# A patch embedding on TensorE: fp32 products in place of split fp32r products

## The chip, the cores and the metric

The kernel runs on one core of a Trainium2 chip. The metric is the device time of one execution in microseconds. A core has five engines with a program each: TensorE (PE in the profile; its weight loads are PEld), VectorE (DVE), ScalarE (ACT), GpSimd (POOL) and SyncE (SP, which here only issues transfers). They run side by side and meet only through semaphores. SBUF is the working memory of 128 partitions; PSUM holds what PE writes.

## The reference

A small vision transformer on 64 images of 96 x 96 x 3. The part that the change touches is the first line, the embedding of patches; the rest is told in a sentence each.

```python
patches = inputs.reshape(b, h // p, p, w // p, p, c)          # p = 16
patches = jnp.transpose(patches, (0, 1, 3, 2, 4, 5)).reshape(b, -1, p * p * c)
h = jnp.einsum('bnf,fh->bnh', patches, W)                     # 2304 tokens x 768 -> 256, fp32
h = h + attn(layernorm(h))    # 16 heads, latent of 72, causal, softmax, output projection
h = h + ffn(layernorm(h))     # quantised activations, ternary weights, square(relu(g)) * u
```

The attention takes scores of each head's query against one shared latent of 72; the feed-forward part quantises its input to 8 bits per row and its three weights to three values.

## The kernel before

The 2304 tokens are 18 tiles of 128. The program is written engine by engine, without a scheduler; the order of each engine is the order of its code, and every dependence is a semaphore that is waited for by its count. It has three stages. The change lies in the first (lines 112 to 443), which embeds the tokens, normalises them for the attention and prepares the attention's weights. All engines meet at its end, before line 446.

A tile t passes these steps. SP loads the pixels (`xr`). POOL copies those of the tile into the order of its 768 features (`xo`, line 226). PE transposes the tile in six pieces of 128 x 128 into two PSUM banks (`x_transposes`, line 404), so that features lie on partitions. The fp32 values are then split into two fp32r parts: ScalarE copies the transposed tile out of PSUM into `xT_hi` (`x_high`, line 254), and VectorE subtracts it from PSUM into `xT_lo` (`x_low`, line 301). The token weights are split once in the same way (`tokw_hi`, line 246, and `tokw_lo`, line 295). PE multiplies (line 419): six chunks of 128 features, for each of them three products, high by high, low by high, high by low, so 18 matmuls with 256 columns that add up in one PSUM bank. ScalarE copies the result to `h` (line 261), VectorE takes mean and variance (lines 368 and 372), ScalarE the root (268), VectorE its reciprocal (377), VectorE (tiles 0 to 7, line 382) or POOL (tiles 8 to 17, line 239) writes the normalised `xn`. PE transposes that in two pieces (434); ScalarE and VectorE keep it as fp16 parts `xnT_hi` (272) and `xnT_lo` (387).

The loop `for s in STEPS` staggers this. In step s PE multiplies tile s, transposes tile s+2 and then the normalised tile s-2. ScalarE keeps `h` of tile s-1, then `x_high` of tile s+1, then the root of tile s-1 and `xnT_hi` of tile s-3. VectorE follows the same pattern. POOL reorders tile s+3 and normalises tile s-1. Some steps hold more: in steps 8 to 11 VectorE looks for the largest weights (`ranges`, lines 305 to 324); after the products of step 11 and the transposes PE turns these maxima (line 439), which waits for the last of them and for `xnT_lo` of tile 8; in step 13 it spreads a power of two (443). From step 15 on ScalarE writes four parts of `wq_hi` (277) and VectorE those of `wq_lo` (351), one a step.

The second stage is attention, which begins with fp16 products at line 633; the third is the feed-forward part.

Of the kernel before, what the change touches and what calls it, by code (L numbers as in the profile page):

```python
# [5 lines left out]
ALU = mybir.AluOpType  # L6
ACT = mybir.ActivationFunctionType
AX = mybir.AxisListType
F32 = mybir.dt.float32
F32R = mybir.dt.float32r  # L10
# [4 lines left out]
P = 128  # L15
# [12 lines left out]
C = 256  # L28
# [11 lines left out]
FC = F // P  # L40
# [20 lines left out]
def vit_tower(nc, x, consts, tok_w, lat_w, lat_b, wd_w, wd_b, out_w, out_b, w_gate, w_up, w_down, out):  # L61
# [3 lines left out]
    with ExitStack() as whole:  # L65
        def sb(name, shape, dt, stack=whole):
            return stack.enter_context(nc.sbuf_tensor(name, shape, dt))

        def sem(name):
            return whole.enter_context(nc.semaphore(name))  # L70
# [41 lines left out]
        with ExitStack() as one:  # L112
            xr = sb("xr", [P, 2, PATCH, GRID, RUN], F32, one)
            xo = sb("xo", [P, 2, F], F32, one)
            xT_hi = sb("xT_hi", [P, 2, FC, P], F32R, one)
            xT_lo = sb("xT_lo", [P, 2, FC, P], F32R, one)
            tokw = sb("tokw", [P, FC, C], F32, one)
            tokw_hi = sb("tokw_hi", [P, FC, C], F32R, one)
            tokw_lo = sb("tokw_lo", [P, FC, C], F32R, one)
            wd = sb("wd", [P, KC, H, L], F32, one)  # L120
            lat = sb("lat", [P, KC, L], F32, one)
            most = sb("most", [P, 5], F32, one)
# [17 lines left out]
            attn_w_in = sem("attn_w_in")  # L140
            memsets = sem("memsets")
            ident_cast = sem("ident_cast")
            tokw_hi_done = sem("tokw_hi_done")
            tokw_split = sem("tokw_split")
            x_transposed = sem("x_transposed")
            x_hi = sem("x_hi")
            x_split = sem("x_split")
            embedded = sem("embedded")
            h_kept = sem("h_kept")
            stats_done = sem("stats_done")  # L150
# [90 lines left out]
            @block.scalar  # L241
            def _(act):
                act.dma_start(ident[:, :], consts[:, 0:P]).then_inc(consts_in, 16)
                act.dma_start(mask[:, :], consts[:, P:P + 68]).then_inc(mask_in, 16)
                act.wait_ge(tokw_in, 16)
                nc.scalar.copy(tokw_hi[:, :, :], tokw[:, :, :]).then_inc(tokw_hi_done, 1)
                act.wait_ge(memsets, 2)

                def x_high(t):
                    u = t % 2  # L250
                    act.wait_ge(x_transposed, t + 1)
                    if t >= 2:
                        act.wait_ge(embedded, t - 1)
                    nc.scalar.copy(xT_hi[:, u, :, :].rearrange("p (a c) t -> p a (c t)", a=2), ps[:, 2 * u:2 * u + 2, 0:3 * P]).then_inc(x_hi, 1)

                x_high(0)
                for s in STEPS:
                    t = s - 1
                    if tile_in(t):
                        act.wait_ge(embedded, t + 1)  # L260
                        nc.scalar.copy(tile_of(t), ps[:, 4 + t % 2, 0:C]).then_inc(h_kept, 1)
                    if tile_in(s + 1):
                        x_high(s + 1)
                    if tile_in(t):
                        act.wait_ge(mv_done, t + 1)
                        if t >= 2:
                            act.wait_ge(rstd_done, t - 1)
                        nc.scalar.activation(std[:, t % 2:t % 2 + 1], mv[:, t % 2, 1:2], ACT.Sqrt, bias=eps[:, 0:1]).then_inc(std_done, 1)
                    t = s - 3
                    if tile_in(t):  # L270
                        act.wait_ge(xn_transposed, t + 1)
                        nc.scalar.copy(kept(xnT_hi, t), ps[:, 6 + t % 2, 0:C].rearrange("p (k t) -> p k t", k=KC)).then_inc(xn_hi, 1)
                    n = s - 15
                    if 0 <= n < W_PARTS:
                        act.wait_ge(prep, 16)
                        kc, m, src = wd_part(n)
                        nc.scalar.activation(wq_hi[:, kc].rearrange("p c l h -> p (c l) h")[:, m, :], src,
                                             ACT.Identity, scale=shrink[:, 0:1]).then_inc(w_hi_done, 1)
                    if n == W_PARTS:
                        nc.scalar.activation(lat_hi[:, :, :].rearrange("p k (l c) -> p k l c", l=8), lat[:, :, :].rearrange("p k (c l) -> p k l c", l=8),  # L280
                                             ACT.Identity, scale=shrink[:, 1:2]).then_inc(w_hi_done, 1)

            @block.vector
            def _(dve):
# [6 lines left out]
                dve.wait_ge(consts_in, 16)  # L291
                dve.tensor_copy(ident16[:, :], ident[:, :]).then_inc(ident_cast, 1)
                dve.tensor_copy(identb[:, :], ident[:, :]).then_inc(ident_cast, 1)
                dve.wait_ge(tokw_hi_done, 1)
                dve.tensor_tensor(tokw_lo[:, :, :], tokw[:, :, :], tokw_hi[:, :, :].bitcast(F32), ALU.subtract).then_inc(tokw_split, 1)
                dve.wait_ge(memsets, 4)

                def x_low(t):
                    u = t % 2
                    dve.wait_ge(x_hi, t + 1)  # L300
                    dve.tensor_tensor(xT_lo[:, u, :, :].rearrange("p (a c) t -> p a (c t)", a=2), ps[:, 2 * u:2 * u + 2, 0:3 * P],
                                      xT_hi[:, u, :, :].bitcast(F32).rearrange("p (a c) t -> p a (c t)", a=2), ALU.subtract).then_inc(x_split, 1)

                def largest(dst, src, axes):
                    dve.tensor_reduce(dst, src, axes, ALU.max, apply_absolute_value=True).then_inc(prep, 1)
# [53 lines left out]
                                                       op0=ALU.mult, op1=ALU.subtract)  # L359
                    ins.then_inc(w_split, 1)  # L360

                x_low(0)
                for s in STEPS:
                    t = s - 1
                    if tile_in(t):
# [5 lines left out]
                            dve.wait_ge(normed, t - 1)  # L371
                        dve.bn_aggr(mv[:, u, :], stats[:, u, :]).then_inc(mv_done, 1)
                    if tile_in(s + 1):
                        x_low(s + 1)
                    if tile_in(t):
                        dve.wait_ge(std_done, t + 1)
                        dve.reciprocal(rstd[:, u:u + 1], std[:, u:u + 1]).then_inc(rstd_done, 1)
# [16 lines left out]
            def _(pe):  # L394
                def x_transposes(t):
                    u = t % 2
                    if t >= 2:
                        pe.wait_ge(x_split, t - 1)
                    for c in range(FC):
                        if c == 0 and t == 0:  # L400
                            pe.wait_ge(x_half_ordered, 1)
                        elif c == (FC // 2 if t == 0 else 0):
                            pe.wait_ge(x_ordered, t + 1)
                        mm = pe.transpose(ps[:, 2 * u + c // 3, (c % 3) * P:(c % 3 + 1) * P], xo[:, u, c * P:(c + 1) * P], ident[:, :])  # L404
                    mm.then_inc(x_transposed, 1)
# [1 line left out]
                pe.wait_ge(consts_in, 16)  # L407
                x_transposes(0)
                x_transposes(1)
                pe.wait_ge(tokw_split, 1)  # L410
                for s in STEPS:
                    if tile_in(s):
                        u = s % 2
                        pe.wait_ge(x_split, s + 1)
                        if s >= 2:
                            pe.wait_ge(h_kept, s - 1)
                        for c in range(FC):
                            for n, (a, wt) in enumerate(((xT_hi, tokw_hi), (xT_lo, tokw_hi), (xT_hi, tokw_lo))):
                                mm = pe.matmul(ps[:, 4 + u, 0:C], a[:, u, c, :], wt[:, c, :],  # L419
                                               start=(c == 0 and n == 0), stop=(c == FC - 1 and n == 2))  # L420
                        mm.then_inc(embedded, 1)
                    if tile_in(s + 2):
                        x_transposes(s + 2)
# [976 lines left out]
```

## Time and profile before

| | us |
|---|---|
| median of the timed runs | 466.09 |
| lowest and highest of them | 465.38, 467.3 |
| the profiled execution | 464.15 |
| its span in the trace | 461.8 |
| PE busy (share of the span) | 359.7 (78%) |
| VectorE busy | 314.2 (68%) |
| ScalarE busy | 255.2 (55%) |
| POOL busy | 206.2 (45%) |

The span is the time from the first to the last instruction in the trace; the profiled execution took 2.35 us more. The shares of busy time are means over the three stages, which have different limits, so for a change in the first stage they say little. The rows to read are those of the first 90 us.

### The profile page before, as it was taken

Reading aid. Unit: us, or ns where it says so; the run is one execution under the profiler, and the core shown is the slowest. Engines: PE = TensorE matmul, PEld = TensorE weight load, DVE = VectorE, ACT = ScalarE, POOL = GpSimd, SP = SyncE. Lnnn points to the kernel's source line nnn. Section 1 sums busy time; section 2 is a strip of 40 time slices with the busy share of each in tenths; the row PEclk is TensorE's granted clock in tenths of the full one; section 3 lists DMA queues with packets and bytes.
Section 4 is the critical chain, followed back from the end, with each engine's and each line's share of the span. In section 5 each row is a group of like instructions: output and inputs, shape, how many; then the busy total and the mean of one; then the engine's idle time right before and its main releaser. Section 6 shows DMA issues by size and latency. Waiting matters only on the chain. (4 is left out here: it accounts for less than half of the span.)

```text
span 461.8 us, 9162 instructions
## 1 busy us (share of the span) xinstructions
PE 359.7 (78%) x3281; PEld 259.1 (56%) x3281; DVE 314.2 (68%) x731; ACT 255.2 (55%) x434; POOL 206.2 (45%) x221
## 2 busy tenths in 40 slices
PE   0799795877888897997997979868965666677784
PEld 0799794553747575584673855735743334444442
DVE  2278977557757949649466496447563789998792
ACT  2365456418474637435355364358703468878785
POOL 1776973205031605206034052083012878888573
PEclk9999999778696899798898897979878599999899
DMA  8944000213043241412412314452300000000011
GB/s 308 311 100 186 1 1 0 67 53 106 16 122 120 79 143 51 121 61 79 151 38 83 110 51 133 151 208 77 116 0 1 0 0 11 32 29 23 23 36 57
DMA packets 33408, 37.57 MB, mean 81 GB/s; under 512 B 7776, under 2 KB 32608, under 8 KB 32864
## 3 DMA queue, kind: packets, MB, share of 16 engines
q1 hardware_dynamic: 33088, 37.05, 25.3%
q8 instruction: 19, 0.31, 0.3%
q10 hardware_dynamic: 288, 0.10, 0.2%
q14 instruction: 13, 0.11, 0.1%
HBM read 13.55 MB, written 2.36 MB: 34 GB/s over the span
## 5 line engine op out<-in xcount | busy, mean ns | idle before, releaser
L1068 POOL TENSOR_TENSOR e<-s,top 128x64 f32<-128x64 f32 (+4 forms) x40 | 22.5, 595 | 129.1 <-DVE top L953 129.1
L803 ACT ACTIVATE qp<-ps,qbias 128x288 f16<-128x288 f32 x72 | 36.0, 503 | 27.4 <-PE ps L633 27.0
L723 PE MATMUL ps<-z_hi,ow_hi 128*128 128x288 f16 x144 | 46.9, 326 | 4.8 <-DVE z_lo L1002 4.8
L633 PE MATMUL ps<-xnT_hi,wq_hi 128*128 128x288 f16 (+1 forms) x144 | 45.5, 316 | 3.7 <-PEq L112 2.0
L723 PE MATMUL ps<-z_lo,ow_hi 128*128 128x288 f16 x144 | 46.8, 325 | 0.0
L723 PE MATMUL ps<-z_hi,ow_lo 128*128 128x288 f16 x144 | 46.5, 323 | 0.0
L633 PE MATMUL ps<-xnT_lo,wq_hi 128*128 128x288 f16 (+1 forms) x144 | 45.0, 313 | 0.0
L910 DVE SCALAR_TENSOR_TENSOR qp<-ps,qbias,qp 128x288 f16<-128x288 f32 x72 | 35.9, 502 | 13.3 <-ACT qp L803 12.9
L695 PE MATMUL ps<-aT,v 108*72 108x512 f16 x64 | 27.9, 439 | 21.8 <-DVE aT L969 14.7
L633 PE MATMUL ps<-xnT_hi,wq_lo 128*128 128x288 f16 (+1 forms) x144 | 44.8, 311 | 0.0
L825 ACT COPY y<-ps 72x512 f32<-72x512 f32 x64 | 36.5, 579 | 11.6 <-PE ps L697 11.1
L1237 POOL TENSOR_TENSOR square<-relu 128x1024 f32<-128x1024 f32 x18 | 34.1, 1895 | 18.6 <-ACT relu L1268 16.7
L226 POOL TENSOR_SCALAR xo<-xr 128x768 f32<-128x768 f32 x17 | 36.3, 2138 | 9.5 <-PE ps L404 9.5
L969 DVE COPY aT<-ps 108x1024 f16<-108x1024 f16 x24 | 16.4, 684 | 35.2 <-PE ps L677 35.1
L658 PE MATMUL ps<-kst,qt_memory 72*128 72x8 f16 (+3 forms) x768 | 33.0, 174 | 9.3 <-DVE qt_memory L924 9.3
L895 ACT ACTIVATE outT<-ps,obias,out_scale 128x288 f32<-128x288 f32 (+1 forms) x16 | 9.4, 589 | 52.8 <-PE ps L723 52.8
L658 PEld LDWEIGHTS ps<-kst,qt_memory 72*128 72x128 f16 x768 | 29.9, 99 | 14.9 <-issue 12.3
L1072 POOL TENSOR_TENSOR z_lo<-z,z_hi 128x1728 f16<-128x1728 f32 (+1 forms) x8 | 27.2, 3402 | 21.6 <-DVE z_hi L999 21.6
L1078 POOL TENSOR_TENSOR a<-e,rtotal 128x64 f32<-128x64 f32 (+4 forms) x40 | 23.9, 629 | 26.7 <-DVE rtotal L965 26.7
L999 DVE CAST z_hi<-z 128x864 f16<-128x864 f32 x24 | 30.7, 1294 | 3.6 <-DMA z<-y 3.6
L1172 PE MATMUL ps<-wuT,xqT 128*128 128x512 bf16 x72 | 19.2, 390 | 17.6 <-DVE act_h L1310 17.6
L419 PE MATMUL ps<-tokw_hi,xT_hi 128*128 128x256 f32 x108 | 32.8, 304 | 0.0
(168 smaller groups left out, 1017.8 us busy)
## 6 DMA issues: line engine op xcount, KB each, us to landing
qT_memory<-qp SPq DMA_DIRECT2D x72, 144.0 KB
z<-y SPq DMA_DIRECT2D x72, 144.0 KB
xr<-in_x_dram SPq DMA_DIRECT2D x2, 2304.0 KB, 11.8
xr<-in_x_dram SPq DMA_DIRECT2D x2, 1152.0 KB, 8.7
out_dram<-h SPq DMA_DIRECT2D x18, 128.0 KB, 1.7
wd<-in_L_attn_Wd_w_dram SPq DMA_DIRECT2D x2, 576.0 KB
z<-in_L_attn_out_w_dram SPq DMA_DIRECT2D x9, 128.0 KB
qT_memory<-in_L_ffn_w_gate_dram SPq DMA_DIRECT2D x1, 1024.0 KB, 5.3
```

What stands on the lines that cost most here:

```text
L226: pool.tensor_scalar(xo[:, u, :].rearrange("p (a r) -> p a r", r=RUN), xr[:, k % 2, :, w, :], 1.0, None, ALU.mult).then_inc(x_ordered, 1)
L419: mm = pe.matmul(ps[:, 4 + u, 0:C], a[:, u, c, :], wt[:, c, :], start=(c == 0 and n == 0), stop=(c == FC - 1 and n == 2))
L633: mm = pe.matmul(ps[0:m, Q_BANKS[c % 3], 0:GT], w, tokens, start=(n == 0), stop=(n == 3 * KC - 1))
L658: mm = pe.matmul(dst, rows, keys, start=(part == 0), stop=(part == 2))
L695: pe.matmul(ps[0:L, Y_BANKS[b], :].rearrange("p (h j t) -> p j h t", j=NJ, t=T8), v[:, i, :], aT[:, n, b * NJ * P:(b + 1) * NJ * P], start ...
L723: mm = pe.matmul(ps[:, m, 0:GT], w[:, c, m * P:(m + 1) * P], zz[:, c, :], start=(n == 0), stop=(n == 3 * LC - 1))
L803: nc.scalar.activation(qp[:, c, 0, :].rearrange("p (r w) -> p r w", w=GRID), by_row(ps[:, Q_BANKS[c % 3], 0:GT]), ACT.Identity, bias=qbias ...
L825: nc.scalar.copy(y[:, :, i * TOK:i * TOK + NJ * T8], ps[0:L, Y_BANKS[i % 2], :].rearrange("p (h t) -> p h t", h=H)).then_inc(y_kept, 1)
L910: dve.scalar_tensor_tensor(out=qp[:, c, 1, :].rearrange("p (r w) -> p r w", w=GRID), in0=by_row(ps[:, Q_BANKS[c % 3], 0:GT]), scalar=qbias ...
L999: dve.tensor_copy(z_hi[:, part, :], z[:, part, :]).then_inc(z_hi_done, 1)
L1072: pool.tensor_tensor(z_lo[:, z_dve(g):LC, :], z[:, z_dve(g):LC, :], z_hi[:, z_dve(g):LC, :], ALU.subtract).then_inc(z_lo_pool, 1)
L1237: pool.tensor_tensor(square[:, s % 2, :], relu[:, s % 2, :], relu[:, s % 2, :], ALU.mult).then_inc(square_done, 1)
```

## The change

Both splits are dropped. The token weights are used as they were loaded, in fp32, and the transposed tile leaves PSUM as it is, in fp32: ScalarE copies the first bank (three of the six chunks), VectorE the second. Both wait for the transposes alone, where VectorE's subtraction waited for ScalarE's copy. PE waits for both halves and multiplies each chunk once, with fp32 operands on both sides. Its arithmetic is then fp32 rather than a sum of three fp32r products.

```diff
-            xT_hi = sb("xT_hi", [P, 2, FC, P], F32R, one)
-            xT_lo = sb("xT_lo", [P, 2, FC, P], F32R, one)
+            xT = sb("xT", [P, 2, FC, P], F32, one)
...
-                act.wait_ge(tokw_in, 16)
-                nc.scalar.copy(tokw_hi[:, :, :], tokw[:, :, :]).then_inc(tokw_hi_done, 1)
                 act.wait_ge(memsets, 2)
 
-                def x_high(t):
+                def x_keep(t):
                     u = t % 2
                     act.wait_ge(x_transposed, t + 1)
                     if t >= 2:
                         act.wait_ge(embedded, t - 1)
-                    nc.scalar.copy(xT_hi[:, u, :, :].rearrange("p (a c) t -> p a (c t)", a=2), ps[:, 2 * u:2 * u + 2, 0:3 * P]).then_inc(x_hi, 1)
+                    nc.scalar.copy(xT[:, u, 0:3, :].rearrange("p c t -> p (c t)"), ps[:, 2 * u, 0:3 * P]).then_inc(x_kept_act, 1)
...
-                dve.wait_ge(tokw_hi_done, 1)
-                dve.tensor_tensor(tokw_lo[:, :, :], tokw[:, :, :], tokw_hi[:, :, :].bitcast(F32), ALU.subtract).then_inc(tokw_split, 1)
                 dve.wait_ge(memsets, 4)
 
-                def x_low(t):
+                def x_keep(t):
                     u = t % 2
-                    dve.wait_ge(x_hi, t + 1)
-                    dve.tensor_tensor(xT_lo[:, u, :, :].rearrange("p (a c) t -> p a (c t)", a=2), ps[:, 2 * u:2 * u + 2, 0:3 * P],
-                                      xT_hi[:, u, :, :].bitcast(F32).rearrange("p (a c) t -> p a (c t)", a=2), ALU.subtract).then_inc(x_split, 1)
+                    dve.wait_ge(x_transposed, t + 1)
+                    if t >= 2:
+                        dve.wait_ge(embedded, t - 1)
+                    dve.tensor_copy(xT[:, u, 3:FC, :].rearrange("p c t -> p (c t)"), ps[:, 2 * u + 1, 0:3 * P]).then_inc(x_kept_dve, 1)
...
                     if t >= 2:
-                        pe.wait_ge(x_split, t - 1)
+                        pe.wait_ge(x_kept_act, t - 1)
+                        pe.wait_ge(x_kept_dve, t - 1)
...
-                pe.wait_ge(tokw_split, 1)
+                pe.wait_ge(tokw_in, 16)
                 for s in STEPS:
                     if tile_in(s):
                         u = s % 2
-                        pe.wait_ge(x_split, s + 1)
+                        pe.wait_ge(x_kept_act, s + 1)
+                        pe.wait_ge(x_kept_dve, s + 1)
                         if s >= 2:
                             pe.wait_ge(h_kept, s - 1)
                         for c in range(FC):
-                            for n, (a, wt) in enumerate(((xT_hi, tokw_hi), (xT_lo, tokw_hi), (xT_hi, tokw_lo))):
-                                mm = pe.matmul(ps[:, 4 + u, 0:C], a[:, u, c, :], wt[:, c, :],
-                                               start=(c == 0 and n == 0), stop=(c == FC - 1 and n == 2))
+                            mm = pe.matmul(ps[:, 4 + u, 0:C], xT[:, u, c, :], tokw[:, c, :], start=(c == 0), stop=(c == FC - 1))
                         mm.then_inc(embedded, 1)
```

In the new kernel the products stand at line 412, the transposes of x at 397, those of the normalised tile at 426, ScalarE's copy at 247 and VectorE's at 294; the turn of the maxima is at line 431.

On PE, in a middle step of the stage, before: the last three products of a tile, the transposes of x and of the normalised tile, and the first of the next tile's products.

```order
L419 MATMUL ps<-tokw_hi,xT_hi 128x256
L419 MATMUL ps<-tokw_hi,xT_lo 128x256
L419 MATMUL ps<-tokw_lo,xT_hi 128x256
L404 MATMUL ps<-ident,xo 128x128 x6
L434 MATMUL ps<-ident,xn 128x128 x2
L419 MATMUL ps<-tokw_hi,xT_hi 128x256
L419 MATMUL ps<-tokw_hi,xT_lo 128x256
L419 MATMUL ps<-tokw_lo,xT_hi 128x256
```

And now, two such steps:

```order
L412 MATMUL ps<-tokw,xT 128x256 x6
L397 MATMUL ps<-ident,xo 128x128 x6
L426 MATMUL ps<-ident,xn 128x128 x2
L412 MATMUL ps<-tokw,xT 128x256 x6
L397 MATMUL ps<-ident,xo 128x128 x6
L426 MATMUL ps<-ident,xn 128x128 x2
```

Nothing changes places; a group of six stands where a group of eighteen stood.

On VectorE, in step 11, whose last operation PE waits for at line 439, before:

```order
L368 BN_STATS stats<-h 128x6
L372 BN_AGGR mv<-stats 128x2
L301 TENSOR_TENSOR xT_lo<-ps,xT_hi 128x768
L377 RECIPROCAL rstd<-std 128x1
L305 TENSOR_REDUCE most<-z 128x1
L323 TENSOR_TENSOR most<-most 128x1
L324 SCALAR_TENSOR_TENSOR most<-bias_most,most 128x2
L387 TENSOR_TENSOR xnT_lo<-ps,xnT_hi 128x2x128
```

And now:

```order
L360 BN_STATS stats<-h 128x6
L364 BN_AGGR mv<-stats 128x2
L294 COPY xT<-ps 128x384
L369 RECIPROCAL rstd<-std 128x1
L297 TENSOR_REDUCE most<-z 128x1
L315 TENSOR_TENSOR most<-most 128x1
L316 SCALAR_TENSOR_TENSOR most<-bias_most,most 128x2
L379 TENSOR_TENSOR xnT_lo<-ps,xnT_hi 128x2x128
```

The copy of 384 elements stands at the place of the subtraction of 768, and the rest is as it was.

## Rows read from the trace of the kernel before

**Rows 1.** Busy time by stretch: us, busy us and instructions per engine, clock, DMA, GB/s.
```profile
16.20:20.20 4.00, 4.00 (x20) 4.00 (x19) 0.96 (x1) 0.80 (x1) 2.96 (x2) 1.00 1.24 240
26.90:54.30 27.40, 27.40 (x237) 27.23 (x235) 23.62 (x58) 14.97 (x37) 21.63 (x12) 1.00 0.29 96
54.30:56.80 2.50, 0.07 (x1) 0.01 (x1) 2.47 (x5) 0.68 (x1) 2.50 (x2) 1.00 0.00 0
63.20:74.60 11.40, 11.40 (x95) 11.09 (x94) 8.89 (x24) 7.25 (x14) 6.02 (x5) 1.00 0.00 0
74.60:83.10 8.50, 1.13 (x4) 0.49 (x4) 5.62 (x14) 4.91 (x10) 2.44 (x2) 0.75 0.00 0
```

**Rows 2.** PE in time: start us, duration us, line, out and in, count.
```profile
47.17 0.28 PE L419 MATMUL ps<-tokw_lo,xT_hi 128*128 128x256 f32 x1
47.29 0.82 PE L404 MATMUL ps<-ident,xo 128*128 128x128 f32 x6
47.94 0.38 PE L434 MATMUL ps<-ident,xn 128*128 128x128 f32 x2
48.08 0.36 PE L419 MATMUL ps<-tokw_hi,xT_hi 128*128 128x256 f32 x1
```

**Rows 3.** ScalarE in time, the copies of tiles 9, 10 and 14 to h.
```profile
47.49 0.37 ACT L261 COPY h<-ps 128x256 f32<-128x256 f32 x1 [0.33 <-PE ps L419]
50.51 0.37 ACT L261 COPY h<-ps 128x256 f32<-128x256 f32 x1 [0.31 <-PE ps L419]
...
65.93 0.37 ACT L261 COPY h<-ps 128x256 f32<-128x256 f32 x1 [1.62 <-PE ps L419]
```

**Rows 4.** Waits of PE: total us, times, longest us.
```profile
PE ps L439 <- DVE xnT_lo L387: 2.5, 1, 2.5
```

**Rows 5.** VectorE in time, its step 11.
```profile
52.48 0.41 DVE L368 BATCH_NORM_STATS2 stats<-h 128x6 f32<-128x256 f32 x1
...
53.93 1.47 DVE L305 TENSOR_REDUCE most<-z 128x1 f32<-128x1280 f32 x1
55.43 0.84 DVE L323 TENSOR_TENSOR most<-most 128x1 f32<-128x1 f32 x1
...
56.27 0.41 DVE L387 TENSOR_TENSOR xnT_lo<-ps,xnT_hi 128x256 f16<-128x256 f32 x1
```

**Rows 6.** ScalarE and VectorE in time, the first and last operation of the ring.
```profile
67.73 1.42 ACT L277 ACTIVATE wq_hi<-wd,shrink 128x576 f16<-128x576 f32 x1
...
82.39 0.42 DVE L387 TENSOR_TENSOR xnT_lo<-ps,xnT_hi 128x256 f16<-128x256 f32 x1
```

**Rows 7.** PE in time, and line 740 by itself (duration ns min/median/max): one fp32 product.
```profile
324.00 0.36 PE L740 MATMUL ps<-sums,ones 128*128 128x3 f32 x2 [1.31 <-ACT y L830]
...
L740 PE MATMUL ps<-sums,ones x2: 243/248/252, 324.0 to 324.1; 128*128 128x3 f32 x2
```

**Rows 8.** PE in time, fp16 transposes and what follows.
```profile
123.47 0.61 PE L677 MATMUL ps<-ident,ap 128*108 128x128 f16 x8
123.92 0.38 PE L695 MATMUL ps<-aT,v 108*72 108x512 f16 x1
```

**Rows 9.** Lines 254 and 301 by themselves: duration ns min/median/max, first and last start.
```profile
L254 ACT CAST xT_hi<-ps x18: 799/800/803, 13.9 to 69.6; 128x768 fp32r<-128x768 f32 x18
L301 DVE TENSOR_TENSOR xT_lo<-ps,xT_hi x18: 924/957/958, 14.8 to 71.0; 128x768 fp32r<-128x768 f32 x18
```

**Rows 10.** VectorE in time, the split of the token weights.
```profile
7.44 1.76 DVE L295 TENSOR_TENSOR tokw_lo<-tokw,tokw_hi 128x1536 fp32r<-128x1536 f32 x1 [3.36 <-ACT tokw_hi L246]
```

**Rows 11.** POOL by line, first 95 us: busy us, mean ns, idle before.
```profile
L226 POOL TENSOR_SCALAR xo<-xr 128x768 f32<-128x768 f32 x17 | 36.3, 2138 | 9.5 <-PE ps L404 9.5
L239 POOL TENSOR_SCALAR xn<-h,mv,rstd 128x256 f32<-128x256 f32 x10 | 12.3, 1229 | 9.7 <-DVE rstd L377 9.7
```

**Rows 12.** Busy time by stretch, at the end of the stage (columns as rows 1).
```profile
79.00:83.10 4.10, 0.69 (x2) 0.29 (x2) 2.92 (x7) 2.45 (x5) 1.22 (x1) 0.50 0.00 0
83.10:85.70 2.60, 2.56 (x11) 1.60 (x12) 0.39 (x1) 0.50 (x1) 2.27 (x1) 0.50 0.03 9
```

More of the change, by code:

```diff
@@ L114, in vit_tower @@
             xo = sb("xo", [P, 2, F], F32, one)
-            xT_hi = sb("xT_hi", [P, 2, FC, P], F32R, one)
-            xT_lo = sb("xT_lo", [P, 2, FC, P], F32R, one)
+            xT = sb("xT", [P, 2, FC, P], F32, one)
             tokw = sb("tokw", [P, FC, C], F32, one)
-            tokw_hi = sb("tokw_hi", [P, FC, C], F32R, one)
-            tokw_lo = sb("tokw_lo", [P, FC, C], F32R, one)
             wd = sb("wd", [P, KC, H, L], F32, one)
@@ L142, in vit_tower @@
             ident_cast = sem("ident_cast")
-            tokw_hi_done = sem("tokw_hi_done")
-            tokw_split = sem("tokw_split")
             x_transposed = sem("x_transposed")
-            x_hi = sem("x_hi")
-            x_split = sem("x_split")
+            x_kept_act = sem("x_kept_act")
+            x_kept_dve = sem("x_kept_dve")
             embedded = sem("embedded")
@@ L253, in x_high @@
                         act.wait_ge(embedded, t - 1)
-                    nc.scalar.copy(xT_hi[:, u, :, :].rearrange("p (a c) t -> p a (c t)", a=2), ps[:, 2 * u:2 * u + 2, 0:3 * P]).then_inc(x_hi, 1)
-                x_high(0)
+                    nc.scalar.copy(xT[:, u, 0:3, :].rearrange("p c t -> p (c t)"), ps[:, 2 * u, 0:3 * P]).then_inc(x_kept_act, 1)
+                x_keep(0)
                 for s in STEPS:
@@ L262, in _ @@
                     if tile_in(s + 1):
-                        x_high(s + 1)
+                        x_keep(s + 1)
                     if tile_in(t):
@@ L360, in weights_low @@
                     ins.then_inc(w_split, 1)
-                x_low(0)
+                x_keep(0)
                 for s in STEPS:
@@ L373, in _ @@
                     if tile_in(s + 1):
-                        x_low(s + 1)
+                        x_keep(s + 1)
                     if tile_in(t):
```

## The prediction

> **What bounds the kernel now.** I read the busy times by stretch first, then the order of PE in time, then the waits of PE, then VectorE and ScalarE around the places where PE stands still. The change touches only the embedding stage, which ends near 83 us of a 461.8 us span. In the rows by stretch the reader is to see that PE is busy for all of 26.9 to 54.3, stands from 54.3 to 56.8, is busy again until 74.6, and is nearly idle from there to 83.1, where VectorE and ScalarE are busy [rows 1]. So three things follow each other.
>
> First, PE sets the pace. From the three-part row of one step: eighteen products, then six transposes of the next-but-one tile (47.29 to 47.94, 0.65 us), then two of the normalised tile (47.94 to 48.08, and a gap of about 0.1 ahead of the next product, 0.24 together), and the next product at 48.08 [rows 2]. ScalarE takes the finished tiles at 47.49 and 50.51 [rows 3], so a step is 3.02 us, and the eighteen products are 3.02 - 0.65 - 0.24 = 2.13 us, 0.118 us each. The weight loads lie under them.
>
> Second, at 56.8 PE has waited 2.5 us for VectorE [rows 4]: the transpose of the weight ranges (line 439) needs the last range and `xnT_lo` of tile 8, and VectorE is late by then. Its step there runs from 52.48 to 56.68 (56.27 and 0.41), 4.2 us of work without a break, the range reductions of lines 305 and 323 among it [rows 5].
>
> Third, the end is a ring between ScalarE (`wq_hi`) and VectorE (`wq_lo`): it starts at 67.73, takes four rounds of some 3.7 us, and the last `xnT_lo` ends at 82.39 + 0.42 = 82.8 [rows 6]. PE has no part in its pace, only in when it starts: its first `wq_hi` stands behind the copy of tile 14 at 65.93 [rows 3].
>
> **The change, part by part.** *The products (the main term).* Six fp32 products replace eighteen fp32r ones. Every fp32 product that is no transpose appears in the trace as two matmul records with two weight loads: the one at line 740 shows x2, of 0.36 us in all, 0.248 each [rows 7]. So a tile gets 12 records, not 6. No row shows a 256-column record of this kind, so I bound it. From below: the two records of line 740 have 3 columns and follow at 0.36 - 0.25 = 0.11 us, which a weight load sets; and 256 columns at one per cycle are the 0.118 us of now. From above: a weight load that nothing hides, 0.11 + 0.213 = 0.33 us. Between them, the nearest rows of true fp32 data are the transposes: six with 128 columns start within 0.65 us, 0.108 each [rows 2], where eight fp16 ones with 128 columns take 123.47 to 123.92, 0.056 each [rows 8]. An fp32 column thus costs twice an fp16 one, 0.84 ns; 256 columns are 0.216 us. I take this value: it is the row with the same data type, and its weight load (0.11) lies under the 0.216. A tile's products are 12 x 0.216 = 2.59 us, against 2.13: +0.46 us.
>
> The Trainium skill bears on this in two places that pull apart. "FP8 and Floating Point Precision", section "TensorE Precision Notes", says that true fp32 takes four passes through the array; four passes of 256 columns at 2.4 GHz are, by estimate, 0.427 us a product and 2.56 us a tile, the rise that I forecast. "Perfetto Trace Analysis", section "Engine Utilization", halves the array's output rate for its fp32 low/high kind; read as a rate for the whole product it gives an estimate of 0.213 us a product and 1.28 us a tile, and the kernel would be faster (first rival). No run so far shows which.
>
> *Through tile 11.* Tile 0 is embedded from 16.2 to 20.2 at 0.21 us a product, the 1.2 GHz step, though the row prints a granted clock of 1.00 [rows 1]; this speed ends about when the tile does, and nothing ahead of it moves. After: in those 4.0 us pass 9.4 records of 0.427, the other 2.6 take 0.56: +0.6; the transposes behind it then run at full speed, -0.3. Tiles 1 to 11: 11 x 0.46 = +5.1. PE reaches the range transpose +5.4 later, at 54.25 + 5.4 = 59.6.
>
> *The stall.* VectorE's 768-element subtraction (0.957) becomes a 384-element copy out of PSUM; ScalarE's 768-element copy (0.800) a 384-element one [rows 9]. Bounds for VectorE's: half of 0.957, and the line through 0.957 for 768 and 0.41 for 256 elements [rows 5], so 0.48 to 0.55; for ScalarE's half of 0.800, and the line through 0.800 and the 0.37 of its 256-element copy [rows 3], so 0.40 to 0.48. I take the upper ends, 0.54 and 0.48, since they hold the fixed part. VectorE's step at tile 10 becomes 4.2 - 0.4 = 3.8 us, and since PE now gives it 3.48 us a step it carries no backlog in. Tile 10 is out at 50.51 + 0.3 + 10 x 0.46 = 55.4; VectorE starts 0.4 later and ends at 59.6 or 59.8. PE's wait of 2.5 us is nearly gone: -2.4. What is late next is PE itself. Sum there: +3.0.
>
> *Tiles 12 to 14 and the ring.* 3 x 0.46 = +1.4, so tile 14 leaves PE 4.4 later. ScalarE's shorter copy ahead of the first `wq_hi` gives 0.3 back. The ring then starts 4.1 later. Tiles 15 to 17 come every 3.48 us against 3.7 of the ring, so they stay hidden, as now.
>
> *What costs nothing.* The two operations that split the token weights end at 7.44 + 1.76 = 9.2 us [rows 10], under the load of x; PE starts its first product at 16.2, behind POOL's reordering and its own transposes. The copies of a tile now run side by side instead of one behind the other; they are needed a step later, so what this saves (about 0.9 us a tile) stays in slack. Two waits replace one on PE; behind them stands everything of PE, but both were met a step ago. The reorder (2.138) and POOL's normalising (1.229) are 3.37 us a step [rows 11], just under the new 3.48. The DMA queues are not touched.
>
> *After the stage.* All engines meet at its end. PE's clock is at half by 79.0, 4.5 us after the last dense work, and is still at half until 85.7 [rows 12], some eleven products of the next stage. After the change the idle gap is about 6.5 us instead of 8.5, so this repeats. Everything else shifts rigidly.
>
> Sum: 0.6 - 0.3 + 5.1 - 2.4 + 1.4 - 0.3 = +4.1 us. The profiled execution took 464.15 us (span 461.8 and 2.35 around it), which gives 468.2; it lies 1.9 below the median of the timed runs, 466.09, from which I predict 466.09 + 4.1 = **470.2 us**.
>
> **Rivals.**
> - *Full-rate passes, faster.* The two records stream one column per cycle, 0.118 each: a tile's products take 1.42 us. For it: it is what the fp32r rows do with the same bytes. Against it: the fp32 transposes at 0.108 for 128 columns. Tile 0 gains 1.4 and tiles 1 to 8 0.71 each, -7.1; then POOL's 3.37 us a step is the bound to tile 14: six steps, 20.2 us against 21.4 between the copies of tiles 8 and 14, -1.2; the ring starts 0.3 sooner. -8.6, 457.5 us.
> - *Mixed, faster.* One record at 0.216 and one at 0.118: 2.0 us a tile, -0.13. Over fourteen tiles -1.8, and VectorE's shorter step cuts the stall by about 1.5: -3.3 with the 0.3, 462.8 us. Nothing in the rows speaks for unequal halves.
> - *Weight loads exposed, much slower.* 0.33 a record is 3.97 us a tile, +1.84; PE then outlasts the ring too: 18 x 1.84 = 33, less the 2.4 and about 5 us of ring: +26, 492 us. Against it: loads of fp32 transposes and of fp32r products lie under matmuls throughout [rows 1].
> - *No change within 0.5%.* The passes cost what I say, but the clock survives the shorter gap (eleven products at 0.24 instead of 0.12, -1.3), and VectorE's earlier finish takes another 0.5 from the ring: +2.3, 468.4 us. For it: the gap shrinks; against it: it stays longer than the 4.5 us after which the clock fell.
>
> **Chances.** My forecast 0.78, full rate 0.08, mixed 0.04, exposed loads 0.03, no change 0.07. A measurement of this kernel tells about 0.5%, 2.3 us, from no change. Faster is the first two rivals, 0.12; same 0.08 with a rest of the forecast's low tail; slower 0.80. The range: the record between 0.20 and 0.23 us moves the fourteen tiles by -2.7 and +2.4 us, so 467.0 to 472.8; it leaves out the fast and the very slow cases.
>
> **What will show it.** In the new profile line 412 should have 216 matmul records, not 108, starting 0.216 us apart, a PE step of 3.48 us between the copies of h, a wait ahead of line 431's transpose under 0.5 us, no wait of PE for either copy of x, and the stage's end near 86.9 us. Records 0.12 us apart would make the forecast wrong in sign; a remaining stall, or a ring that lengthens because ScalarE and VectorE read PSUM at once, would make it wrong in size.

## The result, and the profile after

The changed kernel takes 470.08 us (median; 468.23 to 471.11), the one before 465.98 us in the same series. The ratio is 1.0101 with a 95% interval of 1.0051 to 1.0151: about 4 us slower, as forecast in sign and, in the sum, in size (470.2). The parts of the sum came out otherwise than I had them: the embedding stage ends at 85.15 us, where I had 86.9, and the rest of the loss lies behind it.

| | before | after |
|---|---|---|
| profiled execution, its span | 464.15, 461.8 | 468.23, 466.2 |
| a step of the embedding in the middle | 3.02 | 3.465 |
| wait of PE for the maxima | 2.5 | 0 |
| end of the embedding stage (last `xnT_lo`) | 82.81 | 85.15 |
| first product of the attention | 83.14 | 85.48 |
| from there to its first and its last output | 83.4, 266.8 | 85.6, 268.9 |
| from its last output to the end of the span | 111.9 | 111.8 |

The new products by line (page of the changed kernel: count, busy us, mean ns, idle before), and PE in time at two places, where x12 counts the records of six products:

```profile
L412 PE MATMUL ps<-tokw,xT 128*128 128x256 f32 x216 | 50.8, 386 | 0.0
```

```profile
16.18 3.88 PE L412 MATMUL ps<-tokw,xT 128*128 128x256 f32 x12
19.90 0.82 PE L397 MATMUL ps<-ident,xo 128*128 128x128 f32 x6
20.56 2.76 PE L412 MATMUL ps<-tokw,xT 128*128 128x256 f32 x12
...
51.53 2.76 PE L412 MATMUL ps<-tokw,xT 128*128 128x256 f32 x12
54.12 0.82 PE L397 MATMUL ps<-ident,xo 128*128 128x128 f32 x6
54.78 0.38 PE L426 MATMUL ps<-ident,xn 128*128 128x128 f32 x2
55.00 2.76 PE L412 MATMUL ps<-tokw,xT 128*128 128x256 f32 x12
57.59 0.82 PE L397 MATMUL ps<-ident,xo 128*128 128x128 f32 x6
58.24 0.38 PE L426 MATMUL ps<-ident,xn 128*128 128x128 f32 x2
58.46 0.27 PE L431 MATMUL ps<-ident,most 128*3 128x128 f32 x1
```

108 products are 216 records. Twelve of them take from 51.53 to 54.12, 2.59 us, 0.216 each, and a step is 55.00 - 51.53 = 3.47 us. These rows answer to [rows 2]. The turn of the maxima starts at 58.46 straight behind the transposes; the wait of [rows 4] is gone. VectorE's step 11, which answers to [rows 5], is done at 57.71 + 0.41 = 58.12, before PE comes:

```profile
54.73 0.43 DVE L360 BATCH_NORM_STATS2 stats<-h 128x6 f32<-128x256 f32 x1 [0.32 <-ACT h L254]
...
55.29 0.54 DVE L294 COPY xT<-ps 128x384 f32<-128x384 f32 x1
...
57.32 0.40 DVE L315 TENSOR_TENSOR most<-most 128x1 f32<-128x1 f32 x1
...
57.71 0.41 DVE L379 TENSOR_TENSOR xnT_lo<-ps,xnT_hi 128x256 f16<-128x256 f32 x1
```

It now even waits for `h` at its start (0.32), so it carries no backlog. Its step takes 58.12 - 54.73 = 3.39 us instead of 4.2: about 0.4 of that is the shorter copy, and 0.44 is the maximum of two columns (line 315), 0.40 us where line 323 took 0.84 in [rows 5]; the edit does not touch that operation. The ring answers to [rows 6], from 70.34 to 85.15 (ScalarE and VectorE in time):

```profile
70.34 1.35 ACT L270 ACTIVATE wq_hi<-wd,shrink 128x576 f16<-128x576 f32 x1
...
84.73 0.42 DVE L379 TENSOR_TENSOR xnT_lo<-ps,xnT_hi 128x256 f16<-128x256 f32 x1
```

At the attention's start the clock is at half again, for longer than in [rows 12] (busy time by stretch, same columns):

```profile
83.00:85.40 2.40, 0.23 (x2) 0.00 (x0) 2.15 (x5) 0.68 (x2) 0.00 (x0) 0.56 0.00 0
85.40:90.00 4.60, 4.52 (x20) 2.79 (x21) 1.03 (x2) 1.01 (x3) 3.34 (x1) 0.50 0.06 12
```

The clock is at half until 90.1, 4.6 us into the attention, instead of 2.6 us.

### The profile page after: what moved, and what is told of

It reads as the page before. It is cut to its first block and busy times, and to the rows that moved or that the text cites. A ratio compares the mean times of both kernels' runs of the same rounds, so it can differ in the third digit from the quotient of the medians.

```text
span 466.2 us, 8952 instructions
## 1 busy us (share of the span) xinstructions
PE 367.3 (79%) x3164; PEld 262.0 (56%) x3173; DVE 305.0 (65%) x730; ACT 248.3 (53%) x433; POOL 205.8 (44%) x221
## 5 line engine op out<-in xcount | busy, mean ns | idle before, releaser
L412 PE MATMUL ps<-tokw,xT 128*128 128x256 f32 x216 | 50.8, 386 | 0.0
L625 PE MATMUL ps<-xnT_hi,wq_hi 128*128 128x288 f16 (+1 forms) x144 | 46.5, 323 | 4.1 <-PEq L112 2.2
L625 PE MATMUL ps<-xnT_lo,wq_hi 128*128 128x288 f16 (+1 forms) x144 | 46.5, 323 | 0.0
L625 PE MATMUL ps<-xnT_hi,wq_lo 128*128 128x288 f16 (+1 forms) x144 | 46.3, 322 | 0.0
L412 PEld LDWEIGHTS ps<-tokw,xT 128*128 128x128 f32 x216 | 40.5, 195 | 5.0
L650 PEld LDWEIGHTS ps<-kst,qt_memory 72*128 72x128 f16 x768 | 29.9, 99 | 14.8 <-issue 12.2
```

The lines of the kernel that those rows point to most:

```text
L412: mm = pe.matmul(ps[:, 4 + u, 0:C], xT[:, u, c, :], tokw[:, c, :], start=(c == 0), stop=(c == FC - 1))
L625: mm = pe.matmul(ps[0:m, Q_BANKS[c % 3], 0:GT], w, tokens, start=(n == 0), stop=(n == 3 * KC - 1))
L650: mm = pe.matmul(dst, rows, keys, start=(part == 0), stop=(part == 2))
```

## Experiments

The theory after the result: the change makes every PE step 0.45 us longer and takes the 2.5 us stall away, which leaves +2.3 us in the stage; the other 2 us come behind it, from where the clock stands when the attention starts and from chance. Rivals: the attention is slower by the change in some other way; the stall would have gone by the longer PE steps alone; the record's price is not the stream of its columns.

A time from one series is compared with the kernel before in the same series. Each kernel below also has one trace. "Stage end" is the end of the last `xnT_lo` in it; the load of x lets PE start between 10.06 and 10.74 us, which moves all of a trace.

### Both kernels a second time

No edit.

> The kernel before, unchanged, as a second look. The question: the stage of the embedding became 2.3 us longer with the change, the whole kernel 4.4 us in the two profiles; is the rest the change's or chance? If the attention's time is the same from execution to execution, it again lasts 166.6 - 83.1 = 83.5 us from its first product to its first outT, and 267 us to the last. If it wanders with the places at which TensorE's clock falls and rises, these lengths differ by 1 us or more from the first look, while the embedding stage ends at 82.8 within 0.3 us.

> The changed kernel, unchanged. Theory: every step of the embedding stage is set by TensorE at 3.465 us again, and the stage ends at 85.1 us, or later by up to 1 us if the clock rises later than at 18 us in tile 0. Rival (the surplus of 2 us in the attention belongs to the change): the attention again takes 2 us more than in the kernel before. If it is chance, it comes out within 1 us of it, and the ratio of the times tends to (464.15 + 2.3 to 3.3) / 464.15, 1.005 to 1.007.

The kernel before: ratio to itself 1.0024 (1.0000 to 1.0047), which is how far two series of one program can stand apart. The changed kernel: 469.48 us, ratio 1.0089 (1.0060 to 1.0118). Stage ends 84.10 and 84.79. So my expectation for the kernel before (82.8 within 0.3) missed: its stage was 1.3 us longer than in the first trace. The reason stands in its clock (busy time by stretch, kernel before, second trace):

```profile
53.90:56.60 2.70, 0.35 (x4) 0.11 (x2) 2.67 (x5) 0.80 (x1) 2.70 (x3) 0.95 0.00 0
...
57.90:61.20 3.30, 3.30 (x18) 3.30 (x17) 1.65 (x8) 0.37 (x1) 1.23 (x1) 0.50 0.02 5
61.20:63.80 2.60, 2.60 (x24) 2.60 (x23) 1.35 (x3) 1.35 (x4) 2.42 (x2) 0.95 0.00 0
```

PE stood from 53.9 to 56.6 for the maxima; 1.3 us after it went on, the granted clock fell to half, for 3.3 us, in which it passes 18 records where the next 2.6 us pass 24. The stall thus costs its 2.5 us and sometimes the clock behind it. In three traces with the stall (these two and one below) that happened twice; in ten of the eleven traces in which that wait is 0.3 us or less the clock stays up from 21 to 66 us, and in the eleventh, the one with one fp32r product a chunk, it fell at another wait of PE.

From the attention's first product to its first and last output: 85.1 and 268.6 us before (first trace 83.4 and 266.8), 87.2 and 268.5 after (85.6 and 268.9). To the first output it differs by 1.6 or 1.7 us between the two traces of either kernel; to the last output the second traces agree, and the 2.1 us of the first pair are gone.

### The two halves of the change

Products alone, with the old load on the two other engines (what VectorE writes is not used):

```diff
-nc.scalar.copy(xT[:, u, 0:3, :]..., ps[:, 2 * u, 0:3 * P]).then_inc(x_kept_act, 1)
+nc.scalar.copy(xT[:, u, :, :]..., ps[:, 2 * u:2 * u + 2, 0:3 * P]).then_inc(x_kept_act, 1)
...
-dve.wait_ge(x_transposed, t + 1)
-dve.tensor_copy(xT[:, u, 3:FC, :]..., ps[:, 2 * u + 1, 0:3 * P]).then_inc(x_kept_dve, 1)
+dve.wait_ge(x_kept_act, t + 1)
+dve.tensor_tensor(xT_lo[:, u, :, :]..., ps[:, 2 * u:2 * u + 2, 0:3 * P], xT[:, u, :, :]..., ALU.subtract).then_inc(x_kept_dve, 1)
```

> The fp32 products alone, with the old load on the two other engines: ScalarE copies all 768 elements, VectorE waits for it and subtracts 768 (its result is not used). Theory: step 3.465 us as in the changed kernel, but VectorE's step 11 is 0.4 us longer, so the wait ahead of the turn of the maxima is 0.5 to 1.0 us instead of none, the first part of wq_hi starts 0.3 us later beside that, and the stage ends at 86.0 to 86.5, 3.3 us or more later than before. Rival (the longer TensorE step alone hides VectorE): the wait is 0 and the stage ends at 85.4.

470.28 us, ratio 1.0104 (1.0072 to 1.0136); stage end 87.45. PE in time:

```profile
17.18 4.30 PE L412 MATMUL ps<-tokw,xT 128*128 128x256 f32 x12 [0.65 <-DVE xT_lo L293]
...
60.38 0.27 PE L431 MATMUL ps<-ident,most 128*3 128x128 f32 x1 [0.34 <-DVE xnT_lo L379]
```

VectorE in time, its maximum of two columns in step 11:

```profile
59.66 0.16 DVE L315 TENSOR_TENSOR most<-most 128x1 f32<-128x1 f32 x1
```

The stall is 0.3 us, less than I gave it (0.5 to 1.0). Of the 2.1 us that are gone, 0.7 is this maximum, 0.16 us instead of 0.84; the rest is left to the longer PE steps, under which VectorE has more time. The stage end is later than I gave it, by 1 us, because the first product waits for VectorE, 17.18 instead of 16.18. That has its own cause, told below under what I had not expected.

Copies alone, with eighteen fp32r products; each chunk is multiplied three times by the same values, so the output is not the reference's. ScalarE still rounds the token weights once, into `tokw_r`:

```diff
+xT = sb("xT", [P, 2, FC, P], F32R, one)
...
-for n, (a, wt) in enumerate(((xT_hi, tokw_hi), (xT_lo, tokw_hi), (xT_hi, tokw_lo))):
-    mm = pe.matmul(ps[:, 4 + u, 0:C], a[:, u, c, :], wt[:, c, :],
+for n in range(3):
+    mm = pe.matmul(ps[:, 4 + u, 0:C], xT[:, u, c, :], tokw_r[:, c, :],
```

> The shared copies alone: the transposed tile leaves PSUM as one fp32r tile, copied half by ScalarE and half by VectorE, and eighteen fp32r products follow as before, each chunk's product taken three times, so the output is not the reference's. Theory: the step stays 3.02 us up to tile 10, the wait for the maxima falls from 2.5 to 0.3 to 0.7 us, the ring starts 0.3 us sooner beside that, and the stage ends at 80.3 to 80.8, 2 to 2.5 us sooner than before. Rival (VectorE's copy costs as much as its subtraction, or both engines' reads of PSUM slow each other): no gain. With the first theory the change is products +4.5 to +5 and copies -2 to -2.5.

463.03 us (458.54 to 465.62), ratio 0.9900 (0.9856 to 0.9943); stage end 79.73, 3.1 us sooner than in the first trace before, where I expected 2 to 2.5. PE in time, and VectorE:

```profile
53.82 0.38 PE L432 MATMUL ps<-ident,xn 128*128 128x128 f32 x2
54.06 0.27 PE L437 MATMUL ps<-ident,most 128*3 128x128 f32 x1
```

```profile
53.34 0.16 DVE L319 TENSOR_TENSOR most<-most 128x1 f32<-128x1 f32 x1
...
53.49 0.42 DVE L383 TENSOR_TENSOR xnT_lo<-ps,xnT_hi 128x256 f16<-128x256 f32 x1
```

No wait at all is left: VectorE is done at 53.91, PE comes at 54.06. So each half of the change removes the stall nearly by itself, and the two gains don't add: the copies remove a wait that the longer PE steps hide anyway. By the medians, products +4.8 us, copies -2.4 us (by the ratio, 0.9900, it is -4.7; this kernel's times scatter most), both together +4.0 us, each against the same series of the kernel before. In both halves the maximum takes 0.16 us, so 0.7 us of either gain comes with it; why it is shorter there was not tested.

### What a record's time is made of

```diff
-for c in range(FC):
-    mm = pe.matmul(ps[:, 4 + u, 0:C], xT[:, u, c, :], tokw[:, c, :], start=(c == 0), stop=(c == FC - 1))
+for n in range(2):
+    for c in range(FC):
+        mm = pe.matmul(ps[:, 4 + u, n * P:(n + 1) * P], xT[:, u, c, :], tokw[:, c, n * P:(n + 1) * P],
+                       start=(c == 0), stop=(c == FC - 1))
```

> The changed kernel with every fp32 product cut into two of 128 columns, so 24 records a tile with half the columns each. It asks what a record's time is made of. Theory (an fp32 record streams at two cycles a column, with the weight load of 0.11 us beneath): records start 0.11 us apart, at the edge of the load, and a tile's products take 24 x 0.11 = 2.6 to 2.8 us, the step 3.5 to 3.7. Rival (the 0.216 us is a price per record, whatever its columns): 24 x 0.216 = 5.2 us a tile, a step of 6.1 us. Second rival (one cycle a column, the rest a fixed 0.11): 0.16 each, 3.9 us a tile.

471.51 us in the one run that was timed; it stands here for its trace. Stage end 87.48. PE in time:

```profile
49.86 2.84 PE L415 MATMUL ps<-tokw,xT 128*128 128x128 f32 x24
52.54 0.82 PE L397 MATMUL ps<-ident,xo 128*128 128x128 f32 x6
```

24 records in 52.54 - 49.86 = 2.68 us, 0.112 each, and a step of 3.55 us. With half the columns a record takes half the time: both rivals with a fixed part (0.216 and 0.16) fall. 0.112 is also the pace of the two records of line 740, which have 3 columns (0.11 in [rows 7]). So at 128 columns the stream takes no more than about what a record costs with hardly any columns, and at 256 it alone sets the 0.216.

### What bounds the stage when the products don't

```diff
-mm = pe.matmul(ps[:, 4 + u, 0:C], xT[:, u, c, :], tokw[:, c, :], start=(c == 0), stop=(c == FC - 1))
+mm = pe.matmul(ps[:, 4 + u, 0:C], xT[:, u, c, :], tokw_r[:, c, :], start=(c == 0), stop=(c == FC - 1))
```

(`xT` and `tokw_r` in fp32r.)

> The changed kernel with one fp32r product a chunk, 6 records of 0.118 us a tile; both operands are rounded to fp32r, so the output is less exact than the reference's. It shows what bounds the stage when TensorE's products do not. Theory: to tile 7 a step is 1.9 to 2.3 us, bound by POOL's reordering and TensorE's transposes, from tile 8 on 3.3 us (POOL reorders and normalises), the ring starts at 57 to 59 and the stage ends at 72 to 74 us, 9 to 11 us sooner than before. Rival (the ring or VectorE bounds it already): the end moves by less than 5 us.

456.4 us, ratio 0.9781 (0.9743 to 0.9820); stage end 72.75 + 0.42 = 73.17, in the range that I gave. POOL in time:

```profile
40.77 2.13 POOL L223 TENSOR_SCALAR xo<-xr 128x768 f32<-128x768 f32 x1 [4.90 <-DMA xr<-in_x_dram]
42.89 1.23 POOL L236 TENSOR_SCALAR xn<-h,mv,rstd 128x256 f32<-128x256 f32 x1
44.08 2.14 POOL L223 TENSOR_SCALAR xo<-xr 128x768 f32<-128x768 f32 x1
46.21 1.22 POOL L236 TENSOR_SCALAR xn<-h,mv,rstd 128x256 f32<-128x256 f32 x1
47.40 2.14 POOL L223 TENSOR_SCALAR xo<-xr 128x768 f32<-128x768 f32 x1
```

POOL then paces the stage at 47.40 - 44.08 = 3.32 us a tile, behind a wait of 4.9 us for the third block of x, which neither kernel of the pair meets. PE waits for POOL there for 2.8 us, and its clock is at half from 40.7 to 47.5. The first rival of the prediction (457.5 us) would have ended about here; it describes what a cheap product is worth.

### Keeping the clock over the handover

Extra products into an unused PSUM bank while PE waits at the end of the stage (shown for the kernel before; in the changed one 7 and 4 fp32 products):

```diff
+fill = {TILES: 16, TILES + 1: 24}.get(s, 0)
+if s == TILES:
+    pe.wait_ge(h_kept, TILES - 1)
+for n in range(fill):
+    pe.matmul(ps[:, 4, 0:C], xT_hi[:, 0, n % FC, :], tokw_hi[:, n % FC, :], start=True, stop=True)
...
                         mm.then_inc(xn_transposed, 1)
+                    if s == TILES + 1:
+                        for n in range(14):
+                            pe.matmul(ps[:, 4, 0:C], xT_hi[:, 0, n % FC, :], tokw_hi[:, n % FC, :], start=True, stop=True)
```

> The kernel before with 54 extra fp32r products of 256 columns on TensorE, into an unused PSUM bank, in its idle stretches behind the last tile (16, 24 and 14 of them). They cost nothing where TensorE waits anyway. Theory: the clock stays at 1.00 over the stage's end, and the attention's first products follow at 0.12 us instead of 0.24 for 2.6 to 4.2 us, so the stage ends as before (82.8, or 84.1 where the clock falls in the stall), and the attention is 1.3 to 2.1 us shorter: 464 to 465 us of median. Rival (the attention's start is bound by something else, or the clock falls later for it): its first outT comes 85 us after its first product as in the other looks, and the time stays within 1 us.

> The changed kernel with 11 extra fp32 products (22 records) at the same places (7 and 4). Theory: stage end 84.8 to 85.2 as in the two looks at the changed kernel, no cold start of the attention (4.4 us at half clock in both looks), so 2 us shorter than the changed kernel, 467 to 468 us of median. The difference to the kernel before with the same filling then shows what the change costs without the handover of the clock: by the stage's end 1.0 to 2.3 us. If it is 4 us or more, the loss is not in the stage's length.

The filled kernel before: 464.65 us, ratio 0.9981 (0.9952 to 1.0011), which is not to be told from no gain, stage end 83.49 (the clock fell behind the stall here too). The filled changed kernel: 465.9 us, ratio 1.0025 (0.9998 to 1.0052), stage end 85.38. Busy time by stretch of the latter:

```profile
83.00:85.70 2.70, 2.17 (x10) 1.62 (x11) 2.39 (x5) 0.91 (x3) 0.00 (x0) 1.00 0.00 0
85.70:90.00 4.30, 4.29 (x36) 3.43 (x36) 2.07 (x4) 2.41 (x5) 3.34 (x1) 1.00 0.12 31
```

The clock stays at 1.00, and 36 products pass in 4.3 us where 20 passed in 4.6. Because the changed kernel gained 3.0 us by the ratios (1.0089 to 1.0025) and 3.6 by the medians, more than the 2 us that I gave it, both were run side by side on one chip:

> The changed kernel a third time, beside its filled form on the same chip. The stage ends at 84.8 to 85.4. If the surplus over the stage's 1.0 to 2.3 us comes from the clock at the attention's start, this is 2 us or more slower than the filled form beside it, with a ratio of 1.008 to 1.010 to the kernel before. If it was chance of the earlier series, both have the same ratio within 0.3%.

> The filled form of the changed kernel (11 extra fp32 products in TensorE's idle stretches at the end of the stage). The clock theory gives a ratio of 1.002 to 1.004 again, 2 us or more below the changed kernel beside it. The rival, that the filling saves only the cold products of the attention's start (4.4 us at half clock, 18 products at 0.24 instead of 0.12 us, so 2.1 us), cannot be told from it below that, and gives 1.004 to 1.006.

468.81 us, ratio 1.0085 (1.0054 to 1.0115), against 466.3 us, ratio 1.0014 (0.9985 to 1.0043). Stage ends 85.93 and 85.25; the first is later than I gave it, with PE's start at 10.41 and 4.19 us for tile 0. It was no chance: in the changed kernel the filling is worth 0.7%, 3.3 us by the ratios (2.5 by the medians).

What the cold start costs can be read at the first copy of queries into `qt_memory` (lines 924 and 916 of the two kernels). The table has it for all fourteen traces, in us from the attention's first product; the spread search is the kernel of the next section.

| | clock at half until | first copy of queries | last output |
|---|---|---|---|
| before | 2.6, 4.1 | 13.1, 13.7 | 266.8, 268.6 |
| before, spread search | 4.1 | 13.7 | 268.5 |
| fp32 products alone | 4.0 | 13.8 | 268.5 |
| copies alone | 5.2 | 14.0 | 269.4 |
| one fp32r product a chunk | 4.7 | 14.1 | 269.3 |
| 128 columns a product | 4.5 | 14.1 | 269.2 |
| changed | 4.6, 4.3, 5.2 | 14.2, 14.1, 14.2 | 268.9, 268.5, 269.4 |
| filled: before, spread | not at half | 12.0, 12.2 | 267.2, 267.7 |
| filled: changed | not at half | 12.2, 11.8 | 262.1, 268.5 |

Against the filled forms the cold start costs 1.0 to 1.6 us before and 2.1 us after: +0.5 to +1.1 by the change. The fp32 products are not what lengthens it, since the copies alone have as much of it in a shorter stage. All six traces with the shared copies lie at 14.0 to 14.2, the four others without filling at 13.1 to 13.8; whether the copies are the cause was not tested. The table also shows that the 266.8 us of the first trace before is the exception: the nine other traces without filling lie between 268.5 and 269.4, with the change or without it. The filling gives the changed kernel 0.4 to 1.2 us more than its cold start. I have no row for that, and it stays open.

### A version that beats both

The stall can be removed in the kernel before without touching the products, by starting the search for the largest weights earlier:

```diff
-                    if s == 8:
+                    if s == 6:
                         dve.wait_ge(attn_w_in, 16 * (KC + 1 + LC + 2 + 8))
                         largest(most[:, 0:1], wd[:, 0].rearrange("p h l -> p (h l)"), AX.X)
-                    if s == 9:
+                    if s == 7:
                         largest(most[:, 3:4], wd[:, 1].rearrange("p h l -> p (h l)"), AX.X)
-                    if s == 10:
+                    if s == 8:
                         largest(most[:, 1:2], lat[:, :, :].rearrange("p k l -> p (k l)"), AX.X)
...
+                    if s == 9:
                         largest(most[:, 2:3], ow[:, 0:4, :], AX.XY)
-                    if s == 11:
+                    if s == 10:
                         largest(most[:, 4:5], ow[:, 4:LC, :], AX.XY)
+                    if s == 11:
```

> The kernel before, with VectorE's search for the largest weights spread over steps 6 to 11 instead of 8 to 11 (the same operations in the same order). Theory: the stall ahead of the turn of the maxima falls from 2.5 to about 1.1 us and everything behind it moves by that, the stage ends at 81.2 to 81.5; a clock that fell in the stall in one look (2.4 us of waiting, then 3.4 us at half speed) has less reason to. Rival (VectorE's backlog, not these operations, sets the stall): the stage ends at 82.8 or more, with TensorE waiting for VectorE in steps 6 to 10 as well.

462.52 us, ratio 0.9915 (0.9884 to 0.9946), stage end 79.76. Waits of PE:

```profile
PE ps L436 <- POOL xn L239: 5.3, 2, 3.1
PE ps L635 <- PEq L112: 2.0, 1, 2.0
PE ps L441 <- DVE xnT_lo L389: 0.2, 1, 0.2
```

VectorE in time, the maximum of two columns in its step 11:

```profile
53.05 0.14 DVE L325 TENSOR_TENSOR most<-most 128x1 f32<-128x1 f32 x1
```

0.2 us of the stall is left where I expected 1.1; 0.7 of the difference is this maximum, 0.14 us instead of 0.84. The gain of 3.4 us is above the stall's 2.5. That fits the clock, which fell behind the stall in two of three traces and in neither of the two with the spread search. With the filling on top:

> The kernel before with both: the search for the largest weights spread over steps 6 to 11, and 54 extra fp32r products at the end of the stage. Theory: the two gains add, stage end 79.8 as in the spread form, no cold start of the attention, so 1.3 to 2 us below the spread form: ratio 0.987 to 0.990, about 460.5 us, faster than both kernels. Rival (the attention's time wanders by more than the cold start is worth): ratio 0.991 to 0.993 as the spread form alone.

461.88 us, ratio 0.9921 (0.9890 to 0.9953), stage end 80.21 (PE's start at 10.74). The filled form is not to be told from the spread one, so the rival holds here: either is about 0.8% faster than the kernel before, and by the ratios about 1.7% faster than the changed one (0.9915 and 0.9921 against 1.0085 to 1.0101).

## Why the prediction was right, and where it was not

The sign and the sum were right; 4.1 us forecast, 4.1 us measured. The sum came out because an over-priced stage (+4.1 forecast, +2.3 measured) and a cost that I had put at nothing behind it (about 2 us) cancelled. That is luck. By its own steps:

- **The products.** 12 records a tile, 0.216 us each, 2.59 us a tile: right, and the choice of the fp32 transposes [rows 2] as the nearest row was what decided it. The experiment with 128 columns shows that it is the stream, 0.112. Of the two places in the Trainium skill the trace agrees with "FP8 and Floating Point Precision", section "TensorE Precision Notes" (four passes, by estimate 0.427 us a product; two records take 0.432). The halved rate in "Perfetto Trace Analysis", section "Engine Utilization", agrees too if it is read per record, each of which takes two cycles a column (0.216 us for 256 columns at 2.4 GHz); read for the whole product it is refuted by the same rows.
- **Through tile 11.** +5.4 forecast. Tiles 1 to 11 gave 37.90 - 33.13 = +4.8 instead of +5.1. The head was mis-sized: +0.3 forecast, -0.56 measured (tile 1 starts at 20.56 instead of 21.12). I had let the clock rise at the moment of the one trace. This term is about half of what the stage was over-priced by (0.9 of 1.8 us). The embedding of tile 0 took 3.38, 3.72 and 4.19 us in three traces of the changed kernel, and 3.99 and 3.98 in the kernel before and 3.27 in its filled form; the rise of the clock wanders, and more work in the tile does not show beside it.
- **The stall.** -2.4 forecast, -2.6 measured, and VectorE's copy 0.537 and ScalarE's 0.479 us as taken. VectorE's step took 3.39 us and not 3.8, because the maximum of line 315 took 0.40 instead of 0.84, which no step of mine had; with 0.84 VectorE would have ended at about 58.6, beside PE at 58.46. And what I wrote of it (VectorE's shorter step and PE's longer one together) hid that either nearly does it alone.
- **Tiles 12 to 14 and the ring.** +1.4 and -0.3 forecast; +1.24 and -0.26 measured. The ring itself was 0.27 us shorter, 14.81 instead of 15.08, which I had at nothing. In all, the stage became 2.3 us longer, not 4.1. Against the mean of three traces of the stage before (two of which lost the clock behind the stall) and five after, each counted from PE's first transpose, it is 75.07 - 73.18 = 1.9 us.
- **After the stage.** "Everything else shifts rigidly" is the step that failed. I saw that the clock would be at half again and took the cost for the same; it was 2.1 us instead of 1.0 to 1.6. The measured loss is 4.0 to 4.1 us, and 1.9 to 2.3 of it lie in the stage, so about half lies behind it. Of that half 0.5 to 1.1 us is the cold start. The rest is measured in the times and without a row, and its cause stays open; the first pair of traces, 2.1 us apart from the attention's first product to its last output, does not show it, since the second pair is equal there (268.6 and 268.5). The filling bears the split out: with it in both kernels, on one chip, the difference is 0.44% by the ratios (1.0025 against 0.9981), 2.0 us, and 1.3 us by the medians, instead of 0.85 to 1.0%. The intervals of these two ratios overlap, so 2.0 us is its size only roughly.
- **What costs nothing.** POOL's steps, the side-by-side copies and the two waits of PE cost nothing, as said: PE waits for neither copy. But with the cast of the token weights ScalarE's table was loaded early, see below.
- **No change within 0.5%** said that the clock survives the gap. It did not: it fell at about 83.3, 4.8 us after the last product of tile 17, with two pairs of short transposes on PE in between.

## What to carry to other kernels

On an engine that is the bound, count the records of a form in the trace and not the lines of the program: with 256 columns an fp32 product is two records of 0.216 us and an fp32r product one of 0.118, so six of the former (2.59 us) cost more than eighteen of the latter (2.13 us). When a change both lengthens the pacing engine's steps and shortens another's, price the wait between them once, because either of the two hides it; here the copies gave 2.4 us by themselves and 0.8 us beside the fp32 products (469.48 against 470.28). And a wait of PE can be worth more than its length where the clock may fall behind it: moving the reductions one or two steps earlier gained 3.4 us for a 2.5 us stall.

## What I had not expected of the hardware

The clock fell after a stall of 2.4 us in which PE was otherwise dense, in two of three traces: 1.3 and 0.2 us after it went on, for 3.3 and 3.4 us. At the start of the program the granted clock reads 1.00 while the products of [rows 1] pass at half speed, so there the spacing of records tells the clock and the column does not.

ScalarE loads its table ahead of its first operation, and the edit moves this load. With the split of the token weights gone, the first operation is the copy of tile 0, and the load waits for the transposes (ScalarE in time, changed kernel):

```profile
13.74 1.28 ACT L247 ACT_TABLE_LOAD   x1 [13.74 <-PE ps L397]
15.03 0.48 ACT L247 COPY xT<-ps 128x384 f32<-128x384 f32 x1
```

Before, the load ran from 1.67 to 2.95 us, and the cast of the token weights, the first operation there, began at 5.93, when they had arrived. Now it stands in the path of tile 0. PE's first product still starts at 16.18, because no subtraction follows the copy: it ends at 15.51, under the transposes of tile 1. With the products alone it surfaced, ScalarE's copy then taking to 15.97 and VectorE's subtraction to 17.03, and cost 1 us.

VectorE's maximum of two 128x1 operands (line 323) took 0.84 to 0.90 us in the three traces of the kernel before and its filled form, 0.40 in all five of the changed kernel, 0.16 with either half of the change and 0.14 with the spread search. It decides 0.7 us of the stall. What makes it long was not tested.
